# Vision tower with a routed expert layer: part of the shared network is run between the steps of the last two token groups

### Which function is being tuned?

```
h = tokens(x)                          # patch embedding, 12-head attention: 64 images x 64 tokens, EMB = 192
h = h + gated_attention(layernorm(h))  # gated attention unit with rotary embedding
h = h + ffn(layernorm(h))

def ffn(x):                            # T = 4096 rows, 8 experts, 2 of them for each row
    logits = xf @ Wr.T
    topv, idx = top_k(logits, 2)
    gate_k = softmax(topv, axis=-1)
    moe = sum over the 2 experts of gate * (relu(xf @ W1[e].T + b1[e]) @ W2[e].T + b2[e])
    sh = relu(xf @ sW1.T + sb1) @ sW2.T + sb2
    return moe + 0.1 * 2 * sh          # all in float32
```

### Which lines change?

The first six half groups of the shared network (`MIXED = 6`) are issued between the steps of the last two groups, on all engines; the other ten come after the last group as before, and the last two of them are laid over the first slots. The splits of the shared network work on 512 columns at a time instead of 256. The routing is done in two parts: the first 24 row blocks (six groups) as soon as their logits are there, the last eight after the last group. So that row numbers need not wait for the counts of all rows, each expert has a fixed region of 4096 rows in the list; a slot's first row is looked up in a table (`slot_row`). All eight regions are filled with padding rows ahead, one eighth per group, where before one transfer filled 10,240 rows. The two scopes of memory become one with tiles at given addresses, so that tiles of the later stage lie over those of the earlier. The second half of the diff has the order of TensorE's and VectorE's work in the last two groups; ScalarE has one like it.

```
+REGION = T
+PIECE = REGION // G
+BATCHES = ((0, NT - 2 * SUB), (NT - 2 * SUB, NT))
+BT = NT - 2 * SUB
+HALVES = 2 * G
+HP = HK // 2
+MIXED = 6
...
-    d["slot_rows"] = nc.dram_tensor("slot_rows", [(SLOTS + 1) * SLOT, ROW], F32, kind="Internal").ap()
+    d["slot_rows"] = nc.dram_tensor("slot_rows", [NE * REGION + SLOT, ROW], F32, kind="Internal").ap()
...
+    PARTS = ((0, BT // 2), (BT // 2, BT), (BT, NT))
...
+    def hs_bank(n):
+        return (2, 3)[n % 2] if n < HP * MIXED else (2, 3, 6, 7)[n % 4]
+    def ys_bank(m):
+        return (0, 1)[m % 2] if m < HS * MIXED else (0, 1, 5)[m % 3]
...
+        def fill_pads(g):
+            regions = d["slot_rows"][0:NE * REGION, :].rearrange("(e p) w -> e p w", p=REGION)
+            piece = regions[:, bass.ds(PIECE * g, PIECE), :].rearrange("e (a p) w -> a e (p w)", a=16)
+            pads = d["pad_rows"].rearrange("(a p) w -> a (p w)", a=16).unsqueeze(1).broadcast_to([16, NE, PIECE // 16 * ROW])
+            sp.wait_ge(pads_in, 16 * g + 32)
+            sp.dma_start(piece, pads).then_inc(pads_in, 16)
...
-        sp.dma_start(d["slot_rows"].rearrange("(s p) w -> s p w", p=SLOT),
-                     d["pad_rows"].unsqueeze(0).broadcast_to([SLOTS + 1, SLOT, ROW])).then_inc(pads_in, 16)
...
+            fill_pads(g + 1)
...
+        def load(s, par):
+            row = sp.value_load(slot_row[0:1, bass.ds(s, 1)], min_val=0, max_val=NE * REGION)
+            sp.dma_start(x_slot[:, par], d["slot_rows"][bass.ds(row, SLOT), :].rearrange("(j p) w -> p j w", p=P)).then_inc(x_slot_in[par], 16)
...
+        def send(part, k, gates):
+            pool.wait_ge(gate_set, gates)
+            for t in range(*PARTS[part]):
+                pool.indirect_dma_start(out=d["slot_rows"], out_offset=bass.IndirectOffsetOnAxis(ap=rows[:, k, t:t + 1], axis=0),
+                                        in_=x3_all[:, t, :], in_offset=None).then_inc(sent[part][k], 16)
...
+        both(G - 1)
+        pool.wait_ge(pads_in, 16 * (G + 2))
+        pool.wait_ge(x3_kept, 16 * (G - 2))
+        pool.wait_ge(rows_ready, 1)
+        pool.wait_ge(gates_ready, 1)
+        put_gates(0, 0)
+        put_gates(1, 0)
+        send(0, 0, 2)
+        add_b_gau(G - 1)
+        coef2_of(G - 1)
+        send(1, 0, 2)
+        all_sent(0, 0)
+        put_gates(0, 1)
+        send(0, 1, 3)
+        all_sent(1, 0)
+        put_gates(1, 1)
+        send(1, 1, 4)
+        pool.wait_ge(x3_kept, 16 * G)
+        pool.wait_ge(rows_ready, 2)
+        pool.wait_ge(gates_ready, 2)
+        put_gates(2, 0)
+        send(2, 0, 5)
+        all_sent(0, 1)
+        load_w2(range(0, 2))
+        all_sent(2, 0)
+        put_gates(2, 1)
+        send(2, 1, 6)
+        all_sent(1, 1)
+        load_w2(range(2, 4))
+        all_sent(2, 1)
+        pool.wait_ge(w1_hi, 3 * 6)
+        pool.wait_ge(w1_lo, 2 * 6)
+        load_w2(range(4, NE))
...
+        def hs(h, pairs=range(HP)):
+            if h == 0 and 0 in pairs:
+                pe.wait_ge(shared_hi, 3)
+                pe.wait_ge(shared_lo, 2)
+                pe.wait_ge(one_rows_copied, 1)
+                pe.wait_ge(probs_t_act, SUB * G - 1)
+                pe.wait_ge(probs_t_dve, SUB * G - 1)
+            if h == MIXED:
+                pe.wait_ge(h2_ready, 2 * G)
+            pe.wait_ge(x_hi, 3 * h + 3)
+            pe.wait_ge(x_lo, 2 * h + 2)
+            for b in pairs:
+                n = HP * h + b
+                least(pe, hs_lo_ready, before(hs_bank, n))
+                for i in range(2):
+                    c = 2 * b + i
+                    m = product(pe, psum[:, hs_bank(n), HT * i:HT * i + HT], ws1.weights(slice(P * c, P * c + P)), xs_t.activations(slice(0, HT)))
+                m.then_inc(hs_done, 1)
+        def ys(h, subtiles=range(HS)):
+            if h == 0 and 0 in subtiles:
+                pe.wait_ge(shared_hi, 4)
+                pe.wait_ge(shared_lo, 3)
+                pe.wait_ge(probs_t_act, SUB * G)
+                pe.wait_ge(probs_t_dve, SUB * G)
+            for s in subtiles:
+                m = HS * h + s
+                least(pe, shared_ready, before(ys_bank, m))
+                if first_use(ys_bank, m) and ys_bank(m) == 5:
+                    pe.wait_ge(logits_read, G)
+                for c in range(HK):
+                    if c % 2 == 0:
+                        pe.wait_ge(hs_lo_ready, HP * h + c // 2 + 1)
+                    for i, (h_part, w_part) in enumerate(((hs_hi, ws2_hi), (hs_hi, ws2_lo), (hs_lo, ws2_hi))):
+                        mul = pe.matmul(psum[:, ys_bank(m), 0:EMB], h_part[:, c, P * s:P * s + P], w_part[:, c, :],
+                                        start=(c == 0 and i == 0), stop=(c == HK - 1 and i == 2))
+                mul.then_inc(ys_done, 1)
+        def rank(batch):
+            a, b = BATCHES[batch]
+            pe.wait_ge(mask_ready, batch + 1)
+            pe.wait_ge(ones_ready, 1)
+            pe.wait_ge(att_ready, 2 * SUB * G)
+            n = (b - a) * NE
+            chosen_of = mask[:].rearrange("p t e -> p (t e)")[:, 0:n]
+            pe.matmul(psum[:, RANKS, 0:n], tri, chosen_of, start=True, stop=True)
+            pe.matmul(psum[:, RANKS, n:2 * n], ones[:], chosen_of, start=True, stop=True).then_inc(ranks_done, 1)
+        def last(g):
+            b = g - 1
+            turn_att(g, 0)
+            uv(b, 5)
+            scores(g, 3)
+            proj(g, 0)
+            gqk(b)
+            turn_att(g, 1)
+            uv(b, 6)
+            proj(g, 1)
+            turn_probs(g, 2)
+            uv(b, 7)
+            pv(g, 2)
+            turn_probs(g, 3)
+            uv(b, 8)
+            turn_att(g, 2)
+            hs(0, (0,))
+            kv(b, 0)
+            pv(g, 3)
+            proj(g, 2)
+            hs(0, (1,))
+            kv(b, 1)
+            turn_att(g, 3)
+            kv(b, 2)
+            proj(g, 3)
+            hs(0, (2,))
+            gau(b, 0, (0, 0))
+            ys(0, (0,))
+            hs(1, (0,))
+            ys(0, (1,))
+            turn_xn(g, 0)
+            rank(0)
+            turn_xn(g, 1)
+            gau(b, 1, (3 * g + 1, 2 * g + 1))
+            hs(1, (1, 2))
+            uv(g, 0)
+            ys(1, (0,))
+            uv(g, 1)
+            ys(1, (1,))
+            turn_x3(b, 0, SUB * g + SUB)
+            uv(g, 2)
+            turn_x3(b, 1, 0)
+            hs(2, (0,))
+            uv(g, 3)
+            hs(2, (1,))
+            uv(g, 4)
+            route(b, (0, 1))
+            route(b, (2, 3))
+            hs(2, (2,))
             uv(g, 5)
+            ys(2, (0,))
             gqk(g)
-            for k in range(6, 9):
-                uv(g, k)
-            for c in range(EC):
-                kv(g, c)
+            ys(2, (1,))
+            uv(g, 6)
+            hs(3, (0,))
+            uv(g, 7)
+            hs(3, (1,))
+            uv(g, 8)
+            hs(3, (2,))
+            kv(g, 0)
+            ys(3, (0,))
+            kv(g, 1)
+            ys(3, (1,))
+            kv(g, 2)
+            hs(4)
             gau(g, 0, (0, 0))
             gau(g, 1, (0, 0))
+            ys(4)
+            hs(5, (0,))
             turn_x3(g, 0, SUB * g + SUB)
+            hs(5, (1,))
             turn_x3(g, 1, 0)
+            hs(5, (2,))
+            ys(5, (0,))
             route(g, (0, 1))
             route(g, (2, 3))
+            ys(5, (1,))
+            for h in range(MIXED, HALVES):
+                hs(h)
+                if h == MIXED:
+                    rank(1)
+                if h < HALVES - 1:
+                    ys(h, range(HS) if h < HALVES - 2 else (0,))
...
+        pe.wait_ge(ranks_read, len(BATCHES))
+        turn_x(0, 0, 0)
+        ys(HALVES - 2, (1,))
+        h(0)
+        turn_x(1, 1, 0)
+        ys(HALVES - 1)
+        pe.wait_ge(w2_in, 16 * NE)
+        pe.wait_ge(table_ready, 1)
+        pe.wait_ge(shared_ready, HS * HALVES)
...
+        def pick(batch, k):
+            a, b = BATCHES[batch]
+            n = b - a
+            logits, at = logits_all[:, a:b], at_expert[:, 0:n]
+            if batch == 0 and k == 0:
+                dve.wait_ge(scores_done, SUB * G)
+            dve.wait_ge(logits_read, b // SUB)
+            link(dve.tensor_reduce(top[:, k, 0:n], logits, AX.X, ALU.max))
+            link(dve.tensor_tensor(place[:, 0:n], logits, by_expert(top[:, k, 0:n], n), ALU.is_lt))
+            link(dve.scalar_tensor_tensor(place[:, 0:n], place[:, 0:n], float(NE), by_token(experts_iota, n), ALU.mult, ALU.add))
+            link(dve.tensor_reduce(at, place[:, 0:n], AX.X, ALU.min))
+            link(dve.tensor_tensor(chosen[:, k, 0:n], by_token(experts_iota, n), by_expert(at, n), ALU.is_equal))
+            if k == 0:
+                link(dve.scalar_tensor_tensor(logits, chosen[:, 0, 0:n], -FAR, logits, ALU.mult, ALU.add))
+            else:
+                dve.tensor_tensor(gap[:, 0:n], top[:, 1, 0:n], top[:, 0, 0:n], ALU.subtract).then_inc(gap_ready, 1)
...
+        def place_rows(batch, at):
+            a, b = BATCHES[batch]
+            n = b - a
```

(399 more changed lines are left out.)

1086 lines of the change are left out of this document (417 added, 669 removed).

### What did one profiled run look like?

The page is one execution under the profiler, slowest core; times in us unless marked ns, Lnnn a source line. Parts: engine busy times, 40 slices in busy tenths (PEclk is TensorE's granted clock), DMA queues, the critical chain, the costliest instruction groups (busy, mean ns, idle before and its releaser), DMA issues. The chain is left out here.

```text
span 1011.0 us, 20038 instructions
## 1 busy us (share of the span) xinstructions
PE 901.5 (89%) x5990; PEld 830.5 (82%) x5991; DVE 593.9 (59%) x1216; ACT 485.1 (48%) x997; POOL 325.4 (32%) x415
## 2 busy tenths in 40 slices
PE   5888999999999999986848899968999999999993
PEld 3667888788788878875747899968999999999993
DVE  3777678686767768674428777743444444444341
ACT  4554363544535463542233455524555555555551
POOL 3012130311213020221210577702444454544453
PEclk9998999999999999998769999978999999999997
DMA  8630030201103030200134477851333333333332
GB/s 282 274 105 1 1 111 0 93 16 39 70 0 109 0 109 0 78 16 17 32 123 144 155 228 232 263 172 25 52 48 56 49 47 51 47 51 55 47 47 23
DMA packets 56648, 82.57 MB, mean 82 GB/s; under 512 B 10411, under 2 KB 45836, under 8 KB 55564
## 3 DMA queue, kind: packets, MB, share of 16 engines
q1 hardware_dynamic: 41164, 63.46, 19.6%
q0 software_dynamic: 15456, 18.75, 10.7%
HBM read 55.58 MB, written 31.41 MB: 86 GB/s over the span
## 5 line engine op out<-in xcount | busy, mean ns | idle before, releaser
L1512 POOL DMA_INDIRECT out<-y_slot,tokens x78 | 126.6, 1623 | 101.8 <-ACT y_slot L1584 68.5
L1687 PE MATMUL psum<-w_sb,h_t 128*128 x936 | 158.4, 327 | 0.0
L1687 PEld LDWEIGHTS psum<-w_sb,h_t 128*128 128x128 f32 x936 | 151.2, 191 | 0.0
L114 PE MATMUL psum<-x_t_hi,ws_hi 128*128 128x256 f32 x330 | 102.4, 310 | 23.4 <-DVE hs_lo L1731 7.8
L114 PE MATMUL psum<-x_t_rest,ws_rest 97*128 97x256 f32 x330 | 95.9, 291 | 0.0
L114 PE MATMUL psum<-x_t_hi,ws_lo 128*128 128x256 f32 x330 | 95.7, 290 | 0.0
L114 PE MATMUL psum<-x_t_lo,ws_hi 128*128 128x256 f32 x330 | 95.6, 290 | 0.0
L114 PE MATMUL psum<-x_t_both,ws_both 128*128 128x256 f32 x330 | 95.5, 289 | 0.0
L114 PEld LDWEIGHTS psum<-x_t_hi,ws_hi 128*128 128x128 f32 x330 | 65.7, 199 | 25.5 <-issue 16.2
L399 POOL TENSOR_TENSOR coef<-coef,minus_half 128x4 f32<-128x4 f32 x8 | 8.2, 1021 | 242.3 <-DVE coef L1077 242.3
L1859 DVE TENSOR_SCALAR h_t<-psum 128x512 f32<-128x512 f32 x39 | 27.0, 692 | 85.2 <-PE psum L114 85.2
(11 more groups left out here) (260 smaller groups left out, 2478.1 us busy)
## 6 DMA issues: line engine op xcount, KB each, us to landing
w_sb<-patches SPq DMA_DIRECT2D x7, 1536.0 KB, 6.9
h_t<-w SPq DMA_DIRECT2D x24, 384.0 KB
slot_rows<-pad_rows SPq DMA_DIRECT2D x1, 7760.0 KB
routing<-slot_rows SPq DMA_DIRECT2D x40, 194.0 KB, 2.7
w_sb<-w POOLq DMA_DIRECT2D x8, 576.0 KB, 6.3
h_of_groups<-h SPq DMA_DIRECT2D x8, 384.0 KB, 2.5
w_sb<-x SPq DMA_DIRECT2D x8, 384.0 KB, 3.0
h_t<-h_of_groups SPq DMA_DIRECT2D x16, 192.0 KB, 3.7
```

The lines of the kernel that those rows point to most:

```text
L114: m = pe.matmul(out, stationary[i], moving[i], start=(i == 0), stop=(i == 4))
L1512: pool.indirect_dma_start(out=d["out"], out_offset=bass.IndirectOffsetOnAxis(ap=tokens[:, j:j + 1], axis=0), in_=y_slot[:, j, 1, :], in_of ...
L1687: m = pe.matmul(psum[:, 5 + j, 0:EMB], h_t[:, par, c, P * j:P * j + P], w2[:, bass.ds(e, 1), c, :].rearrange("p a n -> p (a n)"), start=(c ...
```

### How long did it take before?

| | |
|---|---|
| time | 1008.84 us (median of 3) |
| the profiled execution, its span | 1011.0 us |
| PE (TensorE) busy | 901.5 us, 89% |
| DVE (VectorE) busy | 593.9 us, 59% |
| ACT (ScalarE) busy | 485.1 us, 48% |
| POOL (GpSimd) busy | 325.4 us, 32% |
| bytes moved by DMA | 82.57 MB, 82 GB/s in the mean |

### What happened to the run time?

Change in run time: +3.9%.

The changed kernel takes 1046.49 us (median of 4, 1045.35 to 1054.11) against 1008.35 us before: a ratio of 1.0388 with a 95% interval of 1.0347 to 1.0429, so 38 us slower. (The kernel before was timed again beside the experiments: 1010.43 us in the median of seven, and their ratios are to that.) The forecast was 963 us.

The account below looks back on a forecast made before the run. TensorE sets the pace nearly everywhere, losing 68.4 us between last groups and slots; less 15 to 20 us for queues and some 5 us for weights, about 46 us is gained: 1008.8 - 46 = 963 us, range 942 to 986.

Parts of the forecast that it names:

- TensorE starves between the last group and the slots: From 455 to 696 us: 172.6 us of matrix work at full clock, the rest idle time and lower granted clock.
- half groups fill those gaps: Six of the shared network's sixteen half groups run while the last groups wait for VectorE, ScalarE and GpSimd; work not less.
- Some 5 us more for expert weights that now load in a shorter time: Allowance of some 5 us of the loss that stays, for expert weights loaded in a shorter time.
- TensorE should keep its clock: With the gaps between last groups and slots filled, TensorE keeps its clock, before 0.83, 0.67, 0.81 and 0.72 there.
- in-order queues would leave 15 to 20 us: Beside the last group, VectorE's one queue takes in routing and shared-network splitting, so TensorE still waits 15 to 20 us.
- 68.4 us of lost time: From 455 to 696 us, TensorE's idle time and lower granted clock before the change; not all was expected back.
- The named way to be slower: VectorE's and GpSimd's in-order queues and late row writes delay last groups and first slots; with larger fill 1015 us; slower 0.04.
- the larger fill of padding rows finds room: The larger filling of row regions is spread over groups whose transfers leave room; no size given.

### Why was the prediction wrong?

The forecast was 963 us, faster than 1008.8 us by 46 us; the kernel took 1046.49 us. Of the 83.5 us between the two, 67.5 go with a load of 97 rows and 16.0 stay without it. The main cause is one number in the load of the experts' first-layer weights. The third part of each expert's weights used to be loaded as 128 rows of 3 KB; the change loads only the 97 rows that are used. By its share that transfer runs on one of the sixteen DMA engines (0.06, at 25 GB/s, while all compute engines stand idle), and the load of the shared network's input stands behind it in the same queue: ScalarE waited 75.1 us for that input, and TensorE for ScalarE. With 128 rows and nothing else changed the kernel took 978.98 us; with 98 rows 977.28 us. So 97 rows cost about 68 us (1046.49 - 978.98), and the rest of the change gains about 31 us (from 1010.43 us, the kernel before in the same set of runs, to 978.98 us).

Why 97 rows end up on one engine is not shown. The runs have three row counts: 97 at the share of one engine (0.06), 98 and 128 without one (from 440 to 720 us no window of 2 us has a share of 0.06 at 22 to 27 GB/s) and at the same time (977.28 and 978.98 us). On how many engines those two run is not shown either.

Point by point:

- **That TensorE starves between the last group and the slots, and that half groups fill those gaps: right.** In the kernel with 128 rows TensorE is busy 38.98 of the 49 us from 455 us at a clock of 0.92 (before: 35.24 at 0.83), and 19.74 of the 21 us from 504 us at 0.79 (before: 9.95 at 0.67). The table has the moments at which ScalarE begins to split the input of a half group (read from the timelines, us): the sixth half group begins 33 us earlier in the changed kernel than before, and from then on the lead is lost. Against the kernel with 128 rows it is 7 us late at the sixth, 46 us at the eleventh and 65 us at the last.

| half group | before | changed | changed, 128 rows |
|---|---|---|---|
| sixth | 578.23 | 544.80 | 537.97 |
| eleventh | 616.26 | 640.98 | 595.47 |
| last | 654.49 | 701.58 | 636.63 |

- **"Some 5 us more for expert weights that now load in a shorter time": the step that failed.** The 5 us were set aside for loads bunched in time, and nothing in the forecast asks how the transfers themselves had changed. In its place the third parts, loaded in 97 rows, cost about 68 us, and that was not bunching: with 128 rows the same bunching, with more bytes, cost ScalarE 3.5 us of waiting for the input. From the sixth half group to the eleventh the changed kernel needs 19.2 us for each (96.18 / 5), with 128 rows 11.5 us (57.50 / 5).
- **That TensorE should keep its clock: wrong, where it waited.** From 560 to 665 us the granted clock was 0.77 in the mean, where before TensorE was busy 100.44 of 105 us at 1.00. In a stretch in which TensorE did nothing it was 1.00 from 654 to 656 us and 0.50 from 660 to 663 us. The same 5994 recorded matmuls kept TensorE busy for 906.0 us in the changed kernel and 894.4 us with 128 rows, so some 12 of the 68 us are matmuls that ran longer, which fits the lower clock.
- **That in-order queues would leave 15 to 20 us of the 68.4 us of lost time: too small, and how much is the queues is not shown.** Without the 97 rows the gain is 31 us and not 46 us, which by itself would have been within the forecast range. By the forecast's own sum (a window less its busy time times its clock) the kernel with 128 rows still loses 34.9 us from 455 to 660 us, 18.5 of them before 525 us, where the forecast left 20 to 25. TensorE's waits listed there (430 to 680 us) come to 24.9 us, 15.7 of them for VectorE, whose one queue takes in the routing and the splits. That points to the queues, but no run tried it.
- **The named way to be slower, in-order queues, late row writes and the larger fill at 1015 us: not what happened.** All three are in the kernel with 128 rows too, and that one is faster than before.
- **That the larger fill of padding rows finds room: right where it was read.** The fill is 25 MB in eight pieces where 8 MB went out in one. From 200 to 400 us TensorE was busy 186.96 us with it (128 rows) and 187.19 us before, with 1163 matmuls recorded in both and the DMA share at 0.35 against 0.13.

The cause is independent of the interleaving: the kernel before, with its third part loaded in 97 rows and nothing else changed, slowed from 1010.43 to 1091.08 us. And it is not only the queue order. With the 97-row loads issued from ScalarE's queue, the wait for the input was gone (0.4 us), but ScalarE then waited 77.6 us for the weights themselves, which came 20 to 22 us apart, and the kernel took 1037.65 us. How the input came past the weights there is not shown. In the changed kernel one engine's share carried packets of two queues from 656 to 663 us, 43 and 21 of them.

What led past it: the change was read as one of order. The forecast names these loads only as bunched in time; the row count of the third part is not in it, and 97 rows for 128 look like a small saving. The profile of before could not show a transfer that it did not contain; the diff did, in one line of a loader.

### What carries over to other kernels?

When a change touches the row count of a transfer, judge the transfer by that count and not by its bytes: here 98 rows were as good as 128, and 97 cost 68 us. In a trace, a stretch in which all engines are idle and the DMA share is 0.06 points to a transfer on one of sixteen engines; look for what was issued just before it in the queue of the transfer that is waited for. Here, moving the transfer to another queue moved the wait (from 75.1 us for the input to 77.6 us for the weights), and one more row removed it.

### What did the runs show of the hardware that was not expected?

- Transfers of 97 rows of 3 KB ran at 26 GB/s from 473 to 476 us of the changed kernel, where all 25 packets were of SyncE's queue, and in the kernel with 128 rows all transfers together reached 288 GB/s in a window of 20 us (620 to 640 us).
- An issue behind such transfers took longer too: in the changed kernel that of the input's two transfers, right behind the first two experts' weights, took SyncE 12.75 us, where 0.9 us is usual. With 128 rows the same issue took 1.07 us. The rows of the changed kernel:

```profile
464.81 5.89 SPq L524 DMA_DIRECT2D w_sb<-w  x3
470.81 12.75 SPq L504 DMA_DIRECT2D x_in<-x3t  x2
...
497.00 0.86 SPq L504 DMA_DIRECT2D x_in<-x3t  x2
```

- With the larger fill the load `w_sb<-x` of a group (384 KB) took 11.4 us in the median from issue to landing (128 rows, six loads), where before it took 3.0 us (eight loads), and yet TensorE was busy for as long from 200 to 400 us (186.96 and 187.19 us). That the fill is what made these loads slower is not shown.
